# Softmax attention on one core: row maxima from paired bf16 products in two row tiles

**Profiler page.** One profiled execution on the slowest core, in us unless ns is written; L12 is line 12 of the kernel. 1 busy time (PEld: TensorE's weight loads), 2 busy tenths in 40 slices (PEclk: granted clock), 3 DMA queues, 4 the chain that ended last, 5 costly groups with the idle time before them and its releaser, 6 DMA issues. The chain is left out here.

```text
span 1844.6 us, 23580 instructions
## 1 busy us (share of the span) xinstructions
PE 1491.9 (81%) x6927; PEld 696.5 (38%) x6927; DVE 883.7 (48%) x2084; ACT 800.8 (43%) x1450; POOL 483.3 (26%) x459
## 2 busy tenths in 40 slices
PE   4999998998999769995797887987991069999980
PEld 1233332332323235552233332332331048777860
DVE  3877867777678243423322422423427822322117
ACT  1465654555556322224665674664660021122113
POOL 3312203113030032412202202202206034453326
PEclk8899998999889879997998998998995579999995
DMA  8626526255160021116616616617514003443325
GB/s 142 131 44 71 76 39 76 41 71 77 24 78 12 11 81 46 55 51 80 68 26 91 89 24 93 83 24 99 79 36 149 7 29 83 98 125 80 83 23 182
DMA packets 125705, 127.98 MB, mean 69 GB/s; under 512 B 19871, under 2 KB 114087, under 8 KB 125607
## 3 DMA queue, kind: packets, MB, share of 16 engines
q1 hardware_dynamic: 112694, 111.28, 34.8%
q0 software_dynamic: 7680, 10.49, 3.3%
q10 hardware_dynamic: 5232, 5.11, 0.9%
HBM read 51.98 MB, written 19.14 MB: 39 GB/s over the span
## 5 line engine op out<-in xcount | busy, mean ns | idle before, releaser
L448 DVE TENSOR_REDUCE a_neg_max<-a_max 128x1 f32<-128x512 f32 x512 | 325.3, 681 | 97.4 <-PE a_max L598 91.3
L303 ACT ACTIVATE a_probs<-a_score 128x512 f32<-128x512 f32 x512 | 280.7, 598 | 202.3 <-PE a_score L619 195.8
L1308 ACT ACTIVATE c_probs<-c_score 128x512 f32<-128x512 f32 x512 | 269.1, 615 | 97.4 <-PE c_score L1585 78.6
L598 PE MATMUL a_max<-a_k_stack,a_q_stack 97*128 97x512 bf16 x512 | 207.9, 408 | 32.3 <-DVE a_neg_max L448 17.3
L619 PE MATMUL a_score<-a_q_stack,a_k_stack 100*128 100x512 bf16 x512 | 202.2, 398 | 20.4 <-DMA a_q_stack<-a_neg_rows 14.0
L1585 PE MATMUL c_score<-c_q_stack,c_k_stack 96*128 96x512 bf16 x512 | 157.4, 392 | 18.7 <-issue 17.1
L2109 ACT ACTIVATE e_hT<-e_ps_h,d_b 128x640 f32<-128x640 f32 x64 | 50.8, 794 | 214.0 <-PE e_ps_h L2259 214.0
L633 PE MATMUL a_pv<-a_probs,a_v_ones 128*32 128x512 f32 x1024 | 142.6, 630 | 0.4 <-ACT a_sums L284 0.4
L2274 PE MATMUL e_ps_y<-d_w,e_hT 128*128 128x256 f32 x640 | 140.7, 381 | 0.9 <-ACT e_hT L2109 0.9
L2259 PE MATMUL e_ps_h<-e_xT,d_w 128*128 128x320 f32 x512 | 140.8, 436 | 0.5 <-ACT e_xT L2099 0.5
L1599 PE MATMUL c_pv<-c_probs,c_v_pad 128*32 128x512 f32 x1024 | 140.8, 624 | 0.0
(11 more groups left out here) (322 smaller groups left out, 1987.1 us busy)
## 6 DMA issues: line engine op xcount, KB each, us to landing
d_w<-mw SPq DMA_DIRECT2D x16, 1024.0 KB, 7.5
a_k_stack<-a_parts SPq DMA_DIRECT2D x96, 128.0 KB, 4.2
a_q_stack<-a_parts SPq DMA_DIRECT2D x96, 128.0 KB, 6.6
c_k_stack<-c_parts SPq DMA_DIRECT2D x96, 128.0 KB, 5.8
c_q_stack<-c_parts SPq DMA_DIRECT2D x96, 128.0 KB, 7.8
b_w<-fw SPq DMA_DIRECT2D x16, 512.0 KB, 3.8
a_ctxT<-ctxT SPq DMA_DIRECT2D x8, 512.0 KB, 3.5
a_values<-a_sums SPq DMA_DIRECT2D x128, 32.0 KB, 2.0
```

Source lines behind the costliest of these rows:

```text
L303: nc.scalar.activation(probs[:, kc, hh, :], ps_score[hh % 2][:], ACT.Exp, scale=SCALE).then_inc(probs_ready, 1)
L448: nc.vector.tensor_reduce(neg_max[:, (v // HG) % 2, s, v % HG:v % HG + 1], ps_max[(4 * v + s) % MX_RING][:], AX.X, ALU.max, negate=True).t ...
L598: nc.tensor.matmul(ps_max[(4 * v + s) % MX_RING][:], q_stack[par][0:K_MAX, v, s * P:(s + 1) * P], k_stack[par][0:K_MAX, v, :], start=True, ...
L1308: nc.scalar.activation(probs[:, kc, hh, :], ps_score[hh][:], ACT.Sigmoid, scale=SCALE).then_inc(probs_ready, 1)
```

**Timings so far.**

- time, median of 3 runs: 1843.23 us (1840.13 to 1851.5)
- the profiled execution's span: 1844.6 us
- TensorE busy: 1491.9 us, 81%
- DVE busy: 883.7 us, 48%
- ScalarE busy: 800.8 us, 43%
- stretch 100 to 590 us (softmax attention), TensorE busy: 454.5 of 490 us
- the same stretch, DVE busy: 369.1 of 490 us
- the same stretch, ScalarE busy: 276.4 of 490 us

**Task.**

```python
D_MODEL, N_HEADS, HEAD_DIM = 256, 16, 16          # B = 8, Qlen = Klen = 512
qh = (q @ Wq.T + bq).reshape(B, Qlen, N_HEADS, HEAD_DIM).transpose(0, 2, 1, 3)
kh = (k @ Wk.T + bk).reshape(B, Klen, N_HEADS, HEAD_DIM).transpose(0, 2, 1, 3)
vh = (v @ Wv.T + bv).reshape(B, Klen, N_HEADS, HEAD_DIM).transpose(0, 2, 1, 3)
score = jnp.einsum('bhqd,bhkd->bhqk', qh, kh) / np.sqrt(HEAD_DIM).astype(np.float32)
score = jnp.where(kv_mask[:, None, None, :], score, jnp.float32(-10000.0))
attn = jax.nn.softmax(score, axis=-1)
out = jnp.einsum('bhqk,bhkd->bhqd', attn, vh)
out = out.transpose(0, 2, 1, 3).reshape(B, Qlen, D_MODEL)
return out @ Wo.T + bo
...
x = x + _L0_xattn_ref(_layernorm(x, axis=-1), ctx_1024, ctx_1024, mask_BxS2_bf1, ...)
```

**Patch.** Only three leading products of parts and the mask now make the scores from which the maxima are taken. That is 49 rows a head, and heads h and 8 + h lie in rows 0 to 48 and 64 to 112 of their stacks, so that a pair is two products in two row tiles, into the two banks of one double tile. DVE reduces a pair in one instruction. The full scores keep all rows, and the groups of four heads are now two of the lower and two of the upper half. Two double banks hold the maxima, and the transposed rows of negated maxima use one of them too; all other products share one bank. A quad's two pairs stand behind the value products in the first half of the quad. The negated maxima go out in two transfers a group.

```diff
-K_MAX = K_MASK + 1
-K_ALL = K_MASK + 4
-Q_PARTS = (0, 0, 0, 1, 1, 2)
-K_PARTS = (0, 1, 2, 0, 1, 0)
+Q_PARTS = (0, 0, 1, 0, 1, 2)
+K_PARTS = (0, 1, 0, 2, 1, 0)
+
+
+LEADING = 3
+PAIR_ROWS = (tuple(HD * j + (j >= LEADING) for j in range(PAIRS)),
+             tuple(HD * (j + 4) if j < LEADING else HD * (j - LEADING) for j in range(PAIRS)))
+MASK_ROW = (48, 112)
+MAX_ROWS = (slice(0, 49), slice(64, 113))
+NEG_ROW = (97, 48)
+GAP = (51, 64)
+SCORE_ROWS = (100, 113)
...
-        ps_max = [ps(f"max{i}", [P, S]) for i in range(MX_RING)]
+        ps_max = [ps(f"max{i}", [P, KC, S]) for i in range(2)]
         ps_pv = ps("pv", [P, S])
-        ps_a = ps("act", [P, S])
-        ps_d = ps("dve", [P, S])
+        ps_m = ps("misc", [P, S])
...
+        def head_of(g, hh):
+
+            return HC * (hh % KC) + HG // KC * g + hh // KC
+
+
+
+        N_PAIRS = HC * NT
+        NEG_LAG = 9
+
+        def pair_bank(k):
+            return (k + 1) % 2 if k < 2 else (k + sum(k > 8 * g + NEG_LAG for g in range(NG - 1))) % 2
+
+        def neg_bank(g):
+            return g % 2
...
-                sp.dma_start(k_stack[par][K_MASK:K_MASK + 1, :, :],
-                             bass.AP(row.tensor, row.offset, [[S, 1], [0, H], [1, S]])).then_inc(mask_landed, 16)
+                for y in range(KC):
+                    sp.dma_start(k_stack[par][MASK_ROW[y]:MASK_ROW[y] + 1, HC * y:HC * (y + 1), :],
+                                 bass.AP(row.tensor, row.offset, [[S, 1], [0, HC], [1, S]])).then_inc(mask_landed, 16)
...
-            sp.wait_ge(consts, 3)
+            sp.wait_ge(consts, 4)
             for i in range(2):
-                for rows, source, n in ((q_stack[i][K_MASK:K_MASK + 1], q_row[:], 1), (k_stack[i][K_MAX:K_ALL], k_rows[:], 3)):
-                    sp.dma_start(rows, bass.AP(source.tensor, source.offset, [[S, n], [0, H], [1, S]])).then_inc(rows_set, 16)
+                for stack_of, y, first_row, source, n in (
+                        (q_stack, 0, MASK_ROW[0], q_row, 1), (q_stack, 1, MASK_ROW[1], q_row, 1),
+                        (q_stack, 1, GAP[0], zero_rows, GAP[1] - GAP[0]),
+                        (k_stack, 0, NEG_ROW[0], k_rows, 3), (k_stack, 1, NEG_ROW[1], k_rows, GAP[1] - NEG_ROW[1])):
+                    sp.dma_start(stack_of[i][first_row:first_row + n, HC * y:HC * (y + 1), :],
+                                 bass.AP(source.tensor, source.offset, [[S, n], [0, HC], [1, S]])).then_inc(rows_set, 16)
...
-            def neg_in(b, par, g, d):
-                act.wait_ge(d_empty, d + 1)
-                act.dma_start(q_stack[par][K_MAX:K_ALL, HG * g:HG * (g + 1), :], neg_rows[:]).then_inc(neg_landed, 16)
+            def neg_in(b, par, g):
+                act.wait_ge(neg_copied, b * NG + (g + 1))
+                n = HG // KC
+                for y in range(KC):
+                    act.dma_start(q_stack[par][NEG_ROW[y]:NEG_ROW[y] + 3, HC * y + n * g:HC * y + n * (g + 1), :],
+                                  neg_rows[3 * n * y:3 * n * (y + 1), :]).then_inc(neg_landed, 16)
...
-            def maxima(b, v):
-
-                for s in range(NT):
-                    n = b * 64 + (4 * v + s)
-                    dve.wait_ge(max_ready, n + 1)
-                    nc.vector.tensor_reduce(neg_max[:, (v // HG) % 2, s, v % HG:v % HG + 1], ps_max[(4 * v + s) % MX_RING][:], AX.X,
-                                            ALU.max, negate=True).then_inc(max_read, 1)
+            def maxima(b, k):
+
+                i, t = divmod(k, NT)
+                dve.wait_ge(max_ready, b * N_PAIRS + (k + 1))
+                half = HG // KC
+                nc.vector.tensor_reduce(neg_max[:, (i // half) % 2, t, i % half:HG:half], ps_max[pair_bank(k)][:], AX.X,
+                                        ALU.max, negate=True).then_inc(max_read, 1)
...
-                    v = u + MX_LEAD
-                    if v < H:
-                        maxima(b, v)
-                    elif not last:
-                        maxima(b + 1, v - H)
+                    for k in (2 * (u + MX_LEAD), 2 * (u + MX_LEAD) + 1):
+                        if k < N_PAIRS:
+                            maxima(b, k)
+                        elif not last:
+                            maxima(b + 1, k - N_PAIRS)
...
-            def head_scores_max(b, par, v, s):
-                n = b * 64 + (4 * v + s)
-                if v % HC == 0 and s == 0:
-                    pe.wait_ge(stacked[v // HC], b * 192 + 192)
-                if v == 0 and s == 0:
-                    pe.wait_ge(mask_landed, b * 16 + 16)
-                if 4 * v + s >= MX_RING:
-                    pe.wait_ge(max_read, n + (1 - MX_RING))
-                elif v == 0 and s == 0 and not (isinstance(b, int) and b == 0):
-                    pe.wait_ge(max_read, n)
-                nc.tensor.matmul(ps_max[(4 * v + s) % MX_RING][:], q_stack[par][0:K_MAX, v, s * P:(s + 1) * P],
-                                 k_stack[par][0:K_MAX, v, :], start=True, stop=True).then_inc(max_ready, 1)
-
-            def rows_of_maxima(b, g, d):
-                pe.wait_ge(neg_ready, b * 4 + (g + 1))
-                if not (isinstance(d, int) and d == 0):
-                    pe.wait_ge(d_empty, d)
+            def pair_scores(b, par, k):
+
+                i, t = divmod(k, NT)
+                first = isinstance(b, int) and b == 0
+                if k == 0:
+                    for chunk in range(2):
+                        pe.wait_ge(stacked[chunk], b * 192 + 192)
+                    pe.wait_ge(mask_landed, b * 32 + 32)
+                if k in (8 * g + NEG_LAG + 2 for g in range(NG - 1)) or (k == 3 and not first):
+                    g = (k - NEG_LAG - 2) // 8 if k > 3 else -1
+                    pe.wait_ge(neg_copied, b * NG + (g + 1))
+                elif k in (8 * g + NEG_LAG + 1 for g in range(NG - 1)) or k == 2:
+                    pe.wait_ge(max_read, b * N_PAIRS + k)
+                elif not first or k >= 2:
+                    pe.wait_ge(max_read, b * N_PAIRS + (k - 1))
+                for y in range(KC):
+                    rows, h = MAX_ROWS[y], HC * y + i
+                    mm = nc.tensor.matmul(ps_max[pair_bank(k)][:, y, :], q_stack[par][rows, h, t * P:(t + 1) * P],
+                                          k_stack[par][rows, h, :], start=True, stop=True, tile_position=(rows.start, 0))
+                mm.then_inc(max_ready, 1)
+
+            def rows_of_maxima(b, g, last=False):
+                pe.wait_ge(neg_ready, b * NG + (g + 1))
+                if not (last and g == NG - 1):
+                    pe.wait_ge(max_read, b * N_PAIRS + (8 * g + NEG_LAG))
                 for t in range(NT):
-                    mm = nc.tensor.transpose(ps_d[:].bitcast(BF16)[0:3 * HG, t * P:(t + 1) * P],
-                                             neg_parts[:, t, :, :].rearrange("p j h -> p (j h)"), identb[:])
-                mm.then_inc(d_ready, 1)
+                    mm = nc.tensor.transpose(ps_max[neg_bank(g)][:, 0, :].bitcast(BF16)[0:3 * HG, t * P:(t + 1) * P],
+                                             neg_parts[:, t].rearrange("p y j h -> p (y j h)"), identb[:])
+                mm.then_inc(neg_turned, 1)
...
                     pe.wait_ge(a_empty, A_ITEMS)
-                nc.tensor.matmul(ps_score[hh % 2][:], k_stack[par][0:K_ALL, HG * g + hh, kc * P:(kc + 1) * P],
-                                 q_stack[par][0:K_ALL, HG * g + hh, :], start=True, stop=True).then_inc(score_ready, 1)
+                h = head_of(g, hh)
+                rows = SCORE_ROWS[h // HC]
+                nc.tensor.matmul(ps_score[hh % 2][:], k_stack[par][0:rows, h, kc * P:(kc + 1) * P],
+                                 q_stack[par][0:rows, h, :], start=True, stop=True).then_inc(score_ready, 1)
 
             def weighted_values(b, par, w):
...
-                    v = u + MX_LEAD
                     for half in range(2):
-                        for s in (2 * half, 2 * half + 1):
-                            scores(b, par, u, s)
-                            if v < H:
-                                head_scores_max(b, par, v, s)
-                            elif not last:
-                                head_scores_max(b + 1, 1 - par, v - H, s)
+                        for hh in (2 * half, 2 * half + 1):
+                            scores(b, par, u, hh)
                         if half == 0 and u >= PV_LAG:
                             weighted_values(b, par, u - PV_LAG)
                         elif half == 0 and not first:
                             weighted_values(b - 1, 1 - par, QUADS + u - PV_LAG)
+                        if half == 0:
+                            for k in (2 * (u + MX_LEAD), 2 * (u + MX_LEAD) + 1):
+                                if k < N_PAIRS:
+                                    pair_scores(b, par, k)
+                                elif not last:
+                                    pair_scores(b + 1, 1 - par, k - N_PAIRS)
+                            if u % 4 == 1 and u < 12:
```

(136 more changed lines are left out.)

44 lines of the change are left out of this document (21 added, 23 removed).

**Outcome.** Change in run time: +4.0%.

The changed kernel is slower: 1913.57 us, median of 4 runs (1911.42 to 1920.64), against 1841.68 us, median of 4 runs of the kernel before (1830.94 to 1851.5). The ratio is 1.0405, 95% interval 1.0365 to 1.0445. The profiled execution's span went from 1844.6 to 1909.6 us.

The account below looks back on a forecast made before the run. TensorE was taken to bound softmax attention, unevenly. Savings of 2.5 and 0.8 us against losses of 2 and some 4 summed to +2.7 us a batch, 21 us for eight, on about 1843.2 us: 1864 us, range 1815 to 1910.

Parts of the forecast that it names:

- Two row tiles run side by side: A quad's four maximum products on TensorE: 0.5 instead of 0.88 us plus a 0.1 switch; 2.5 us saved a batch.
- filled quad: One of nine quads a batch where a projection or another product already fills TensorE's wait; about 0.28 us saved in each.
- Bare quads: Three quads a batch with nothing behind them; products moved behind the values make about 3.5 instead of 3.1 us.
- the second transfer of the negated maxima: Transfer in the three quads with nothing behind them, said to add some time; 2 us a batch together with their lengthening.
- The transposes cost 0.5 to 1.5 us: Four quads a batch: TensorE stands until DVE has read the just-issued pair's bank; some 4 us a batch.
- The lower bounds: TensorE's stand at the transposes until DVE has read the bank, put at roughly 0.4 + 1.2 us.
- DVE's shorter work: One 1024-column reduction replaces two, saving 0.08 us each, 2.5 a batch; a third on the path, 0.8 us.
- tiles that don't overlap: Case in which TensorE's row tiles do not run side by side: about 1915 us; no chance of its own given.

**Why the prediction had the side right and the size wrong.**

The forecast was slower: 1864 us, range 1815 to 1910, with a chance of 0.47 for this side. The measured 1913.57 us lies outside, at more than three times the loss (72 us for 21). The main cause of the measured loss is that TensorE works in program order and the transposes of the maxima's rows were put directly behind the pair whose PSUM bank they overwrite: TensorE stood there 45.8 us in all. Moving only these transposes behind the next two scores gave back 45 us (1868.8 us). That the two figures are alike is chance: 28.4 us of the wait stayed, and the gain is 30 us of shorter waits, at the transposes and behind them, with an estimated 15 us at most of higher clock. With the pairs moved behind the scores as well, and the transposes into the next quad, the kernel took 1836.2 us, the time of the kernel before.

Step by step (a quad is four scores with their products of maxima and values, 16 in each of eight batches):

- **Two row tiles run side by side, 0.28 us saved in a filled quad.** The mechanism held: four products in 0.54 us instead of 0.88, and a quad with a projection behind it fell from 4.57 to 4.23 us. The Trainium skill, "TensorEngine Tiling (Array Packing)", section "Key Properties", says that tiles work independently and that changing the tiling mode drains the engine. The trace agrees: every change between full products, column tiles and row tiles costs about 0.09 us more from start to start. But the saving was booked for nine quads a batch, and only some showed it: quad 2 stayed at 4.6 us, quad 3 rose from 4.9 to 5.3, and in quad 7 a wait for the negated maxima took it. In the mean the six filled quads 0, 2, 3, 4, 7 and 8 rose by 0.4 us a batch together, where 1.7 were to be saved: 17 us in all, 12 of them in quad 7.
- **Bare quads take about 3.5 instead of 3.1 us.** Held: 3.42 against 3.10. Booked with the second transfer of the negated maxima were 2 us a batch; the three bare quads rose by 0.75, which is 10 us less in all. With the pairs alone moved behind the third and fourth score a bare quad took 2.89 us and the kernel 1900.1 us.
- **The transposes cost 0.5 to 1.5 us in four quads, some 4 us a batch.** This is the step that failed, in size. From one group of value products to the next it was 2.1, 1.9 and 1.3 us more in quads 1, 5 and 9 and 1.3 over quads 10 to 13, in the median of six batches. The means, which are what adds up, are 1.3, 1.9, 1.4 and 1.2: 5.9 a batch. Quads 10 to 12 also hold three of the forecast savings (0.8), so the transposes cost an estimated 6.7 us a batch, 54 us in all instead of 32. The lower bounds came from one reduction, 0.4 + 1.2 us, reached on time, and most places came near it (1.1 us of idle time each). In the second quad of a batch DVE is still busy with the next batch's mask and statistics, and TensorE stood up to 3.2 us.
- **DVE's shorter work gives 0.8 us a batch.** It gave nothing that shows, 6 us in all. The wait at the maxima fell by 9.9 us, and the longer one at the transposes took its place: the same DVE work is waited for, one instruction later.
- **What the sum left out or had too small.** First, the start: a pair takes a head of each half, so the first pair needs both halves of the queries in the stack; it started 7.8 us later, and as late in the kernel that was as fast as the one before. Second, the negated maxima: only the second transfer was priced, under 1 us a batch, and the scores waited 24.4 instead of 14.0 us for them. The two transfers by themselves are not the reason, since with both moves, and still two transfers, this wait was 3.4 us. Nor are they issued later for the transposes' sake: ScalarE's queue sends them behind the third quad of a group in either kernel. At the longest wait of all, 4.74 us, they were issued at 339.4 and 340.2 us, the scores went on at 348.55, and from 336 to 350 us the 16 DMA engines were busy throughout, with twelve transfers of query parts among others. Why the wait is so much shorter with both moves stays open. Third, the clock: behind such waits the engine works at the lower of its two levels for a while. After a wait of 4.74 us a group of value products took 1.94 us, against 1.07 at 2.4 GHz. Between 100 and 590 us 15 of 97 such groups ran at the lower level, against 7 of 108 before. Over softmax attention that is about 110 instead of 55 us at the lower level, worth at most an estimated 28 us (half of the difference, if it had work all the time), contained in the differences of quads above.

In the profiled executions the loss was 65 us, 44 more than forecast. Of these the transposes make an estimated 22, the savings that did not come in filled quads 17, the later start 8 and DVE's part 6; the bare quads take 10 off. How much of the 22 and the 17 is the clock was not taken apart by any run.

The forecast named 1915 us for tiles that don't overlap. That number was met, but not for that reason: the tiles overlap.

**What to carry to other kernels.**

On an engine that works in program order, what shorter work is worth depends on its new place: before moving a product, ask what it was filling, and keep an instruction that reuses a PSUM bank well away from the instruction that filled it (here one quad, 3 to 4 us, was enough), since the reader's latency and its own queue lie between them. Price such a wait from the reader's busiest moment, not from one instruction's duration, and add what follows it at the lower clock. Here, once the waits were gone, the paired kernel was still only as fast as the kernel before (ratio 0.9984, interval 0.9958 to 1.0009): it starts 8 us later, and with the pairs in front of a projection, which adds one more change of tiling, a filled quad takes 4.44 us instead of 4.23.

**What the runs showed of the hardware that was not expected.**

Moving the transposes behind two scores gave back 45 us, moving the pairs 13, and a kernel with both moves 77, more than the sum. It is not quite the same pair of moves, since there the transposes went on into the next quad; a kernel with that move alone was not run. With the pairs behind the scores and the transposes still behind the pairs, the engine went on standing 45.6 us and the granted clock stayed at 0.91; with both moved it rose to 0.96.

A short wait can stay without a name in TensorE's idle time, since the modelled ends overlap. In the kernel with the pairs alone moved, two scores take 0.88 us at 336.16 us instead of the 0.61 at 335.08, with no idle time named, and the second starts 0.27 us late. Distances from start to start show it.
